# Four layers on one core: the order of the second layer's expert blocks, its loads and its output projection, and a third layer begun by halves

**Trace summary.** One profiled execution on the slowest core, in us unless ns is written; L12 is line 12 of the kernel. 1 busy time (PEld: TensorE's weight loads), 2 busy tenths in 40 slices (PEclk: granted clock), 3 DMA queues, 4 the chain that ended last, 5 costly groups with the idle time before them and its releaser, 6 DMA issues.

```text
span 1439.4 us, 19138 instructions
## 1 busy us (share of the span) xinstructions
PE 1265.9 (88%) x6450; PEld 785.6 (55%) x6450; DVE 738.1 (51%) x2023; ACT 621.3 (43%) x1536; POOL 102.8 (7%) x114
## 2 busy tenths in 40 slices
PE   4888889668888795899999989979999999999995
PEld 2634443354236543565656568656666666666853
DVE  4677635553113227888787870134444344445447
ACT  1624443277772111555545530424444454443043
POOL 3230000050400040000000000000000000000000
PEclk9989999866999898999999999989999999999998
DMA  8000000300202242000000000110000000000000
GB/s 217 12 1 3 2 25 0 123 29 5 84 1 61 64 141 86 15 15 12 12 8 8 8 0 1 70 62 23 23 11 23 22 12 22 20 15 1 1 0 29
DMA packets 26108, 45.75 MB, mean 32 GB/s; under 512 B 3854, under 2 KB 22254, under 8 KB 24694
## 3 DMA queue, kind: packets, MB, share of 16 engines
q1 hardware_dynamic: 23766, 35.25, 7.6%
q0 software_dynamic: 2256, 9.37, 2.3%
HBM read 37.50 MB, written 9.18 MB: 32 GB/s over the span
## 4 chain that ended last, share of the span: by engine, by line
PE 67%; DVE 15%; issue 9%; ACT 4%; DMA 2%; POOL 1%; SPq 1%; another core or an unknown queue 0%; ACTq 0%; DVEq 0%; POOLq 0%
PE bank L834 12%; PE bank L850 8%; PE bank L841 7%; PE bank L819 5%; PE bank L827 5%; PE bank L845 4%; PE bank L723 3%; PE bank L707 3%; PE bank L624 2%; PE bank L1047 2%; PE bank L1009 2%; DVE W L1664 1%; PE bank L1138 1%; PE bank L1096 1%; PE bank L1124 1%
## 5 line engine op out<-in xcount | busy, mean ns | idle before, releaser
L1166 ACT COPY R<-bank 128x512 f32<-128x512 f32 (+4 forms) x203 | 114.2, 583 | 344.5 <-PE bank L850 142.8
L1737 DVE CUSTOM_DVE_ANT_0 bank<-bank,seltab 128x128 f32<-128x128 f32 (+3 forms) x256 | 127.0, 497 | 173.4 <-PE bank L841 170.9
L834 PE MATMUL bank<-XNT,W 128*128 128x512 f32 x416 | 200.5, 607 | 6.9 <-ACT R L1166 3.8
L1298 ACT ACTIVATE R<-bank,nm 128x128 f32<-128x128 f32 (+3 forms) x256 | 135.9, 531 | 102.3 <-DVE nm L1737 101.3
L841 PE MATMUL bank<-R 128*128 128x512 f32 (+3 forms) x384 | 134.3, 434 | 0.0
L1274 ACT ACTIVATE PT<-bank 128x512 f32<-128x512 f32 (+3 forms) x256 | 109.7, 521 | 55.1 <-PE bank L712 40.1
L834 PEld LDWEIGHTS bank<-XNT,W 128*128 128x128 f32 x416 | 75.4, 191 | 101.8 <-issue 93.7
L819 PE MATMUL bank<-W,R 128*128 128x256 f32 x576 | 125.3, 380 | 2.7 <-ACT R L1166 2.7
L819 PEld LDWEIGHTS bank<-W,R 128*128 128x128 f32 x576 | 109.1, 190 | 18.1 <-issue 1.9
L845 PE MATMUL bank<-identf,R 128*128 128x128 f32 x640 | 112.4, 275 | 7.4 <-DVE R L1754 5.8
L850 PE MATMUL bank<-PT,R 128*128 128x128 f32 (+3 forms) x384 | 112.0, 435 | 5.6 <-ACT PT L1166 4.2
(11 more groups left out here) (247 smaller groups left out, 1831.4 us busy)
## 6 DMA issues: line engine op xcount, KB each, us to landing
W<-in_wq SPq DMA_DIRECT2D x32, 128.0 KB, 2.0
W<-in_wo SPq DMA_DIRECT2D x2, 2048.0 KB, 7.7
W<-in_egu SPq DMA_DIRECT2D x1, 2816.0 KB
R<-xg SPq DMA_DIRECT2D x5, 512.0 KB, 4.6
W<-in_wk SPq DMA_DIRECT2D x20, 128.0 KB, 2.1
W<-in_wv SPq DMA_DIRECT2D x20, 128.0 KB, 2.0
yg<-R SPq DMA_DIRECT2D x5, 512.0 KB, 3.2
W<-in_wa SPq DMA_DIRECT2D x2, 1024.0 KB, 6.2
```

The lines of the kernel that those rows point to most:

```text
L834: ins = mm(bank[:, :], wqkv23[:, s, c, :], XNT[:, c, b * SEQ:(b + 1) * SEQ], start=c == 0, stop=c == DC - 1)
L1166: return nc.scalar.copy(dst, src)
L1298: return fn(Pr[c][:, 0:n], PS[c][:, 0:n], ACT.Exp, scale=-1.0, bias=nm[:, c:c + 1], accum_out=esum[:, c:c + 1])
L1737: return dve.tensor_tensor_reduce(out=s[:, 0:n], in0=s[:, 0:n], in1=mask_row[:, SEQ - n:SEQ], scale=-1.0, scalar=-MASKED, op0=ALU.add, op1 ...
```

**Starting point.**

- time, median of 3 runs: 1433.45 us (1433.2 to 1434.49)
- profiled execution: 1441.19 us
- its span in the trace: 1439.4 us
- TensorE matmul busy: 1265.9 us (88%)
- VectorE busy: 738.1 us (51%)
- ScalarE busy: 621.3 us (43%)
- chain that ended last: TensorE 67%, VectorE 15%, issue 9%, ScalarE 4%, DMA 2%
- granted TensorE clock, mean: 0.947

**Reference program.**

```python
def _layernorm(x, axis=-1, eps=1e-05):
    m = jnp.mean(x, axis=axis, keepdims=True)
    v = jnp.var(x, axis=axis, keepdims=True)
    return (x - m) / jnp.sqrt(v + eps)
...
    logits = jnp.einsum('td,ed->te', xf.astype(jnp.float32), gate_w)
    probs = jax.nn.softmax(logits.astype(jnp.float32), axis=-1)
    weights, indices = jax.lax.top_k(probs, K)
    weights = (weights / weights.sum(-1, keepdims=True)).astype(x.dtype)
...
    g = jnp.einsum('td,edh->teh', xf, w_gate)
    u = jnp.einsum('td,edh->teh', xf, w_up)
    h = jax.nn.silu(g) * u
    out = jnp.einsum('teh,ehd,te->td', h.astype(jnp.float32), w_down.astype(jnp.float32), combine.astype(jnp.float32))
    sgate = jax.nn.sigmoid(xf @ shgate_w)[:, None]
    sh = jax.nn.silu(xf @ shw_gate) * (xf @ shw_up) @ shw_down
    out = out + (sgate * sh).astype(jnp.float32)
...
x = x + s * g
xn = _layernorm(x, axis=-1)
s = _L2_attn_ref(xn, L2_attn_w_aq, L2_attn_w_ak, L2_attn_w_av, L2_attn_w_ao)
```

**Change tried.** SyncE loads the third layer's first projection weights before it waits for the scattered rows, and loads a quad as soon as its slot is free, ahead of the store of results. TensorE and ScalarE run the expert blocks right after the second attention; turning the heads and the output projection come behind them, and the shared expert after that. The layer norm works by halves (one for each sequence) in all layers. In the third layer the first half's statistics, scaling and transposes are put between the last tiles of the shared expert, and the projections of the first sequence come before the transposes of the second. VectorE weighs the gathered rows between the products of the shared expert. The banks of the first projections change.

```diff
         STEPS2 = NH * TILES
 
 
-        PJ2 = [("q", 0, 0, 6), ("k", 0, 0, 7), ("q", 1, 0, 4), ("k", 1, 0, 5), ("v", 0, 0, 6), ("v", 1, 0, 7)]
+        PJ2 = [("q", 0, 0, 4), ("k", 0, 0, 5), ("v", 0, 0, 6), ("q", 1, 0, 7), ("k", 1, 0, 4), ("v", 1, 0, 5)]
         N_FIRST = len(PJ2)
         KV2_UNITS = {1: ("k", 0), 3: ("k", 1), 5: ("v", 0), 6: ("v", 1)}
         EVENT2 = {1: N_FIRST}
...
                 r = QUAD * (i % 2)
                 sp.dma_start(xblk[:, r:r + n1 - n0, :], block_rows(xg, i)).then_inc(xblk_in[i % 2], 16)
 
+            sp.dma_start(wqkv23[:, 0], W["wq2"][0]).then_inc(wq_in, 16)
+            sp.dma_start(wqkv23[:, 1], W["wk2"][0]).then_inc(wk_in, 16)
+            sp.dma_start(wqkv23[:, 2], W["wv2"][0]).then_inc(wv_in, 16)
             sp.wait_ge(scattered, 16 * 2 * NT)
             load_rows(0)
             load_rows(1)
-            sp.wait_ge(out_ps, NT * 2)
-            sp.dma_start(wqkv23[:, 0], W["wq2"][0]).then_inc(wq_in, 16)
-            sp.dma_start(wqkv23[:, 1], W["wk2"][0]).then_inc(wk_in, 16)
-            sp.dma_start(wqkv23[:, 2], W["wv2"][0]).then_inc(wv_in, 16)
             for i in range(NQUAD):
                 n0, n1 = quad(i)
                 r = QUAD * (i % 2)
-                if 1 <= i < NQUAD - 1:
-                    sp.wait_ge(xblk_ps, n0)
-                    load_rows(i + 1)
+                if i + 2 < NQUAD:
+                    sp.wait_ge(xblk_ps, n1)
+                    load_rows(i + 2)
                 sp.wait_ge(y_blk_sb, n1)
                 sp.dma_start(block_rows(yg, i), yblk[:, r:r + n1 - n0, :]).then_inc(y_out[i % 2], 16)
             wq, wk, wv = W["wq2"], W["wk2"], W["wv2"]
+            sp.wait_ge(out_ps, NT * 2)
             sp.dma_start(wo23, W["wo2"]).then_inc(ld["wo2"], 16)
             sp.wait_ge(ffn[1]["y_ps"], NT)
             sp.dma_start(rope2, W["rope2"]).then_inc(ld["ffn2"], 16)
...
             pool.wait_ge(const_made, 1)
 
             def ln_rstd(l):
-                pool.wait_ge(var_ready, l + 1)
-                own(pool.tensor_scalar(rstd[:, :], mv[:, :, 1], LN_EPS, None, ALU.add))
-                pool.tensor_tensor(rstd[:, :], rstd[:, :], mhalf[:, 0:NT], ALU.pow).then_inc(rstd_ready, 1)
+                for b in range(B):
+                    r = rstd[:, TPB * b:TPB * (b + 1)]
+                    pool.wait_ge(var_ready, B * l + b + 1)
+                    own(pool.tensor_scalar(r, mv[:, TPB * b:TPB * (b + 1), 1], LN_EPS, None, ALU.add))
+                    pool.tensor_tensor(r, r, mhalf[:, 0:TPB], ALU.pow).then_inc(rstd_ready, 1)
 
             def stack_part2(l, m, nq, nk):
 
...
         def _(pe):
             mm, tr = pe.matmul, pe.transpose
 
-            def ln_transpose(l):
+            def ln_transpose(l, pairs=range(LN_PAIRS)):
 
                 if l == 0:
                     pe.wait_ge(ld["identf"], 16)
-                for k in range(LN_PAIRS):
+                for k in pairs:
                     pe.wait_ge(xn_ready, NT * l + 2 * k + 2)
                     for m in range(2):
                         for c in range(DC):
...
                     if u >= 2:
                         pe.wait_ge(ca["pt_sb"], u - 1)
                     else:
-                        free(2 + u)
+                        free(4 + u)
                     turn_tile(u).then_inc(ca["pt_ps"], 1)
 
                 def values(u):
...
                     if unit >= 1:
                         pe.wait_ge(ca["o_used"], unit)
                     else:
-                        free(4)
+                        free(2)
                     value_tiles(unit % 2, vv2[g % 2][b]).then_inc(ca["o_ps"], 1)
 
+                pe.wait_ge(xnt_ready, LN_PAIRS * 2 + 2)
+                project(0)
+                project(1)
+                pe.wait_ge(ffn[1]["f"], NT)
+                project(2)
+                ln_transpose(2, (2, 3))
                 pe.wait_ge(xnt_ready, LN_PAIRS * 3)
-                for e in range(N_FIRST):
-                    project(e)
+                project(3)
+                project(4)
                 for u in range(4):
                     scores(u)
+                project(5)
                 for u in range(STEPS2):
                     turn(u)
                     if u + 4 < STEPS2:
...
 
                 pe.wait_ge(ld["ffn1"], 80)
                 pe.wait_ge(owner_ready, 1)
+                pe.wait_ge(coreb[1]["pb_ready"], (NG * B * TPB + 1) * GH)
 
                 def turn_rows(n):
                     q = n // QUAD
...
                     pe.wait_ge(hT_sb, n + 1)
                     if n >= 2:
                         pe.wait_ge(y_blk_sb, n - 1)
-                    else:
-                        pe.wait_ge(s_ready, NT * 2)
                     for j, w in enumerate((wda1, wdb1)):
                         ins = mm(PS[6 + n % 2][:, 0:D], hblkT[n % 2][:, j * P:(j + 1) * P],
                                  w[:, bass.ds(owner[n], 1), :].rearrange("p a n -> p (a n)"), start=j == 0, stop=j == 1)
...
                     if 1 <= i <= NBLK:
                         owner[i - 1] = pe.value_load(owner_i[0:1, i - 1:i], min_val=0, max_val=E - 1)
                         gate_up(i - 1)
+                    if i == 3:
+                        pe.wait_ge(coreb[1]["otok_done"], NG * B + 2)
                     if i >= 3:
                         down(i - 3)
+                pe.wait_ge(xblk_sb, NBLK)
+                pe.wait_ge(h_blk, NBLK)
+                pe.wait_ge(hT_sb, NBLK)
+                pe.wait_ge(y_blk_sb, NBLK)
 
             def shared1():
                 f = ffn[1]
                 nm = len(SH1)
-                pe.wait_ge(xblk_sb, NBLK)
-                pe.wait_ge(h_blk, NBLK)
                 for b in range(B):
                     for n, (c0, r) in enumerate(SH1):
                         k = b * nm + n
...
                                 ins = mm(PS[2 * s + i][0:r, :], sgu1[:, s, c, c0:c0 + r], XNT[:, c, b * SEQ:(b + 1) * SEQ],
                                          start=c == 0, stop=c == DC - 1)
                         ins.then_inc(f["gu_ps"], 1)
-                pe.wait_ge(y_blk_sb, NBLK)
+                pe.wait_ge(s_ready, NT * 2)
                 pe.wait_ge(f["h"], B * nm)
                 for m in range(NT):
+                    if m == NT - 2:
+                        ln_transpose(2, (0, 1))
                     if m >= 2:
                         pe.wait_ge(f["f"], m - 1)
                     for n, (c0, r) in enumerate(SH1):
...
                         ins.then_inc(f["y_ps"], 1)
 
             for l in range(4):
-                ln_transpose(l)
+                if l != 2:
+                    ln_transpose(l)
                 if l < 2:
                     if l == 0:
                         router(0, rw0, E)
                     project01(l)
                     attention01(l)
+                    if l == 1:
+                        experts1()
                     turn_heads(l)
                     out_projection(l, OT01, (wo0, wo1)[l], DC)
                     if l == 0:
                         ffn0()
                     else:
-                        experts1()
                         shared1()
                 else:
                     (attention2, attention3)[l - 2]()
...
             def copy(dst, src):
                 return nc.scalar.copy(dst, src)
 
-            def ln_copy(l):
-
-                for k in range(LN_PAIRS):
+            def ln_copy(l, pairs=range(LN_PAIRS)):
+
+                for k in pairs:
                     act.wait_ge(xnt_ps, LN_PAIRS * l + k + 1)
                     src = PS[k][:, :].rearrange("p (m c t) -> p c m t", m=2, c=DC)
                     dst = XNT[:, :, 2 * k * P:(2 * k + 2) * P].rearrange("p c (m t) -> p c m t", m=2)
...
                     act.wait_ge(ca["o_ps"], unit + 1)
                     copy(OT23[:, head, b * SEQ:(b + 1) * SEQ], PS[6][:, :]).then_inc(ca["o_used"], 1)
 
-                for e in range(N_FIRST):
-                    store_v(e)
+                store_v(2)
+                ln_copy(2, (2, 3))
                 for u in range(3):
                     exponent(u)
+                store_v(5)
                 for u in range(STEPS2):
                     if u + 3 < STEPS2:
                         exponent(u + 3)
...
                     if m >= 2:
                         act.wait_ge(f["xup"], m - 1)
                     fn(gpost[m % 2], fpost[m % 2], ACT.Silu).then_inc(f["g"], 1)
+                    if m == TPB:
+                        ln_copy(2, (0, 1))
 
             def ffn23(l):
                 f = ffn[l]
...
                         fn(y, y, ACT.Silu).then_inc(f["g"], 1)
 
             for l in range(4):
-                ln_copy(l)
+                if l != 2:
+                    ln_copy(l)
                 if l < 2:
                     if l == 0:
                         router_act(0)
...
                     if l == 1:
                         router_act(1)
                     attention01(l)
+                    if l == 1:
```

(59 more changed lines are left out.)

**Forecast.** The prediction took TensorE to set the time where the change acts. Row loads 20 us, third layer net 1 and norms 6 sum to 27 us off, giving 1406.5, predicted as 1407 us, range 1399 to 1416.

**Outcome.** Faster: a run takes 1.7% less time than it did.

| | before | changed |
|---|---|---|
| time, median of 4 runs | 1433.97 us (1433.2 to 1434.57) | 1410.62 us (1406.43 to 1413.82) |
| ratio | | 0.983, 95% interval 0.981 to 0.986 |
| profiled execution, its span | 1441.19 us, 1439.4 us | 1413.82 us, 1412.0 us |

A forecast was written before the change was run, and what follows sets the result against it.

The forecast's parts named there:

- the place of the row loads: Expert stage, 80.2 us on TensorE: loads issued once their buffer is free remove four waits and slow products, 20 us off.
- the output projection only changes its place: Output projection moved behind the experts: about 10 us go in front and come back over the gathers, nothing won directly.
- the third layer's earlier start would be lost: Third layer's attention: VectorE waits for five loads issued after the last shared product, so the tail's gain is lost again.
- the net, put at 1 us won: Shorter tail and third layer's start together: the gain less VectorE's new wait for loads, about 1 us.
- 8 from the shorter tail: Tail of the shared expert: weighing the gathered rows moves under the shared products, perhaps 8 us gained.
- 7 of wait: Before the third layer's attention: VectorE arrives some 4 us after the last shared product and stands for about 7.
- the norm by halves saves about 2 us: Norms of layers one, two and four: GpSimd works on one half during the other's statistics, about 2 us each, 6 us.
- 20 + 1 + 6: Whole kernel: 20 us from the row loads, 1 net at the third layer, 6 from the norms, sum 27 us.

**Why the prediction was right.**

The forecast was 1407 us, 27 under before; it is 1410.62, 23.4 under.

The main cause is the place of the row loads. Four times, before, TensorE reached a block whose rows had not landed, because SyncE had put their load behind a store that waited for results of a block three steps on. It stood for 12.3 us in all, and after three of the four waits the products took up to twice their time (2.57 to 2.71 us for a block's four gate-and-up products, which take 1.35 otherwise). Behind the second and third waits the granted clock was 0.56 and 0.57 of full speed, while through the changed kernel's stage, which has no such wait, it was 1.00. The forecast put 20 us on it, from 80 us of expert stage against 60 us of work at 2.49 us a block. The stage fell from 80.4 to 61.1 us. With only the row loads moved in the kernel before, the time fell by 18.0 us to 1416.15; with only the row loads put back in the changed kernel, it rose by 20.7 to 1431.32. The Trainium skill (DMA: Bandwidth & Descriptors, Rules for kernel authors) has the rule: issue the DMA early, wait on its semaphore late. The trace agrees: the load takes as long as before (4.4 us to landing, median, against 4.6), and all that changed is what stood ahead of it in SyncE's list.

The forecast that the output projection only changes its place, and that putting it under the gathers wins nothing directly, fits the runs, but none moved it alone. With the row loads put back, everything else in the change together gave 2 us, with an interval from 5.6 us faster to 1.4 slower; with the row loads moved in both, it gave 5.5 (1416.15 against 1410.62).

The forecast also said that the third layer's earlier start would be lost, because VectorE begins that layer's attention only when five loads (rope tables, mask, two feed-forward weights, bias), issued after the last shared product, have landed. That was right in its mechanism. The forecast had VectorE arriving 4 us after the last shared product and standing for about 7; it arrived after 4.0 (530.1 to 534.1) and stood for 7.61. With these five loads issued earlier the kernel took 1402.18 us, 8.4 less. The mis-sized term is the net, put at 1 us won: 8 from the shorter tail less 7 of wait. From the first shared product to the third attention's first turned tile, before takes 68.2 us, the changed kernel 70.4, and the changed kernel with the five loads early 61.7. So the tail and the earlier start won 6.5 us, the wait cost 8.6, and the net is 2.2 us lost.

That the norm by halves saves about 2 us in each of the layers one, two and four was right for the places where TensorE waits for it: it started the router 2.2 us earlier, and cut the idle time before the transposes by 2.5 and 2.2 us in layers two and four. With these three norms in one piece again the kernel took 1415.5 us, 4.9 more, but the intervals of the two overlap, so for the whole kernel the 6 us that the forecast put on the norms fit and are not settled.

The terms, 20 + 1 + 6, so measure about 18 to 21, -2 and 5 to 7. Their sum, 21 to 26, holds the measured 23.4. What remains between 1407 and 1410.62 is the third layer's 3 us and a spread of the runs of the same kernel (1406.43 to 1413.82) as large.

**What to carry to other kernels.**

An engine that issues loads and stores works through one list: a load that stands behind a store's wait inherits that wait, however free its buffer is. To price it, compare the stage with blocks times the undisturbed step, since the idle time alone (12.3 of 20 us here) leaves out the slow products behind the waits. And when work is pulled forward, look at every load whose issue hangs on the end of what came before: of the 11.6 us from the last shared product to the landing of the last load (530.1 to 541.7), which the norm used to cover, 7.61 became the next wait.

**What the runs showed of the hardware.**

Two VectorE instructions of the first layer's norm, which take 0.41 us otherwise, took 3.50 and 4.33. Beside the first of them GpSimd filled 4096 columns (3.51 us); beside the second it issued three loads and then filled 3072 columns (2.68 us). Each of the two ended 0.13 to 0.15 us after a fill did (15.59 against 15.46, 20.17 against 20.02). So the first layer's second half takes 8.39 us for four tiles where the first takes 1.38. VectorE, and then GpSimd, in the changed kernel's timeline:

```profile
10.35 1.38 DVE L1548 TENSOR_SCALAR XN<-X,mv,rstd 128x256 f32<-128x256 f32 x4
12.09 3.50 DVE L1548 TENSOR_SCALAR XN<-X,mv,rstd 128x256 f32<-128x256 f32 x1 [0.36 <-POOL rstd L458]
...
15.84 4.33 DVE L1548 TENSOR_SCALAR XN<-X,mv,rstd 128x256 f32<-128x256 f32 x1
```

```profile
11.95 3.51 POOL L515 MEMSET R<- 128x4096 f32 x1
...
17.34 2.68 POOL L519 MEMSET W<- 128x3072 f32 x1
```

The Trainium skill (SBUF — State Buffer, SBUF: two separate sides) says that the two engines share a pair of ports, and that a GpSimd instruction and a VectorE one that works in a mode with two ports lock each other out of it, each for the whole of the instruction. The first of the two instructions agrees with such a lock: it began 0.14 us after the fill and ended with it. The second began before its fill (15.84 against 17.34), and what held it until then isn't shown. No row shows which mode they ran in, and no run here moved the fills to test it.

The router's products at the start took 4.02 us in one trace and 6.97 in five, while the granted clock recorded from 10 to 36 us was 0.93 in the one and 1.00 in the five. The recorded clock doesn't explain the difference, and its cause stays open. Durations and record disagree right behind it too: in the five traces the first four 512-column projection products took 3.76 us at a recorded 1.00, twice the 1.88 to 1.94 of the next four.
